# FiLM applied with tokens on partitions, h moved by DMA transposes instead of through TensorE

## The edit

FiLM is applied to y with tokens on partitions. The gain and shift of a unit are then rows that vary along the free axis: they are computed for all batches on 16 partitions, stored to a DRAM tensor, and each unit's pair of rows (2 x 512 floats) is fetched into gb with a load that broadcasts it to 128 partitions. VectorE does normalisation and FiLM in two passes (film_a: y less its mean, times gain, from PSUM; film_b: times 1/std, plus shift); ScalarE no longer passes over y before the tanh. SiLU and the split into halves keep tokens on partitions, in hhl, and four more DMA transposes a step build hT. TensorE has no transposes of y; each output product waits for its own tile's move. y and the output take the banks 6, 7, 5 and 3, one for each tile. The low halves of the first two key tiles come behind that of the first value tile in VectorE's stream, and those of the last two between the outputs. The last step's output uses the same code as the others. Queries, then values are still done four at a time, in three banks; the order is now a list.

```diff
-G, LNB, FS, FB, BK, BE = 0, 4, 8, 12, 16, 20
-NV = 28
+G, LNB = 0, 4
+NV = 8
 PRODUCTS = ((HI, HI), (HI, LO), (LO, HI))
-LAST = (0, 1, 2, 7)
+PLAIN = ("k0", "k1", "k2", "k3", "q0", "q1", "q2", "q3", "v0", "v1", "v2", "v3")
+YBANK = (6, 7, 5, 3)
...
+            def h_move(v, t):
+                n0 = count(sp, 4 * v + t + 1)
+                n1 = count(sp, 4 * v - 3 + t)
+                sp.wait_ge(s_rows, 16 * 4)
+                sp.wait_ge(pool_hlo, n0)
+                if reused(v, 1):
+                    sp.wait_ge(pe_o, n1)
+                elif t == 0:
+                    sp.wait_ge(pe_film, 8)
+                sp.dma_start_transpose(hT[:, :, :, P * t:P * t + P].rearrange("p a k n -> p (a k) n"),
+                                       hhl[:, t % 2].rearrange("p a n -> p (a n)")).then_inc(s_ht[t], 16)
+
+            def load_film_rows(v, L, b):
+                n = count(sp, 4 * v)
+                sp.wait_ge(s_fst, 16 * 2)
+                if reused(v, 1):
+                    sp.wait_ge(dve_fb, n)
+                sp.dma_start(gb[:, :, :].rearrange("p a n -> p (a n)"), film_d[L][bass.ds(b, 1), :].to_broadcast((P, 2 * D))).then_inc(s_gb, 16)
+
+            def film_vectors(L):
+                for i, name in enumerate(("fs", "fb")):
+                    sp.dma_start(frow[i], vec[L][name].rearrange("(a n) -> a n", a=1).to_broadcast((B, D))).then_inc(s_frow, 16)
+                for i in range(2):
+                    sp.dma_start(frow[2 + i], vec[L]["be"][D * i:D * i + D].rearrange("(a n) -> a n", a=1).to_broadcast((B, D))).then_inc(s_frow, 16)
...
+            def store_film_rows(L):
+                sp.wait_ge(dve_film, L + 1)
+                sp.dma_start(film_d[L], th[0:B, :, :].rearrange("p a n -> p (a n)")).then_inc(s_fst, 16)
+
+            def moves(u, rows, mask=None, side=None, x=None, out=None, tail=True):
...
                     x_move(u + 1, 3, side)
-                key_move(u, 0)
                 query_move(u, 0)
-                key_move(u, 1)
+                h_move(v, 0)
+                load_film_rows(u, *rows)
                 query_move(u, 1)
+                h_move(v, 1)
                 if x:
                     load_x(*x)
+                h_move(v, 2)
+                h_move(v, 3)
+                key_move(u, 0)
+                key_move(u, 1)
+                query_move(u, 2)
                 key_move(u, 2)
-                query_move(u, 2)
+                query_move(u, 3)
                 key_move(u, 3)
-                query_move(u, 3)
...
-                def h_lo(c):
-                    pool.wait_ge(act_hhi, 4 * v + c + 1)
-                    tt(hT[:, LO, c, :], zc(c), hT[:, HI, c, :], ALU.subtract).then_inc(pool_hlo, 1)
+                def h_lo(t):
+                    pool.wait_ge(act_hhi, 4 * v + t + 1)
+                    tt(hhl[:, t % 2, LO, :], yh[:, t, :], hhl[:, t % 2, HI, :], ALU.subtract).then_inc(pool_hlo, 1)
 
                 def y_std(t):
-                    pool.wait_ge(dve_yvar, 4 * v + t + 1)
+                    pool.wait_ge(dve_yag, 4 * v + t + 1)
+                    tt(yvar[:, t:t + 1], ymv[:, t, 1:2], c1(Bu[0], EPSY), ALU.add).then_inc(pool_yvar, 1)
+                    pool.wait_ge(pool_yvar, 4 * v + t + 1)
                     tt(yr_std[:, t:t + 1], yvar[:, t:t + 1], mhalf[:, 0:1], ALU.pow).then_inc(pool_ystd, 1)
-                    n = count(pool, 4 * v + t + 1)
-                    pool.wait_ge(s_rows, 16 * 12)
-                    pool.wait_ge(pool_ystd, n)
-                    pool.tensor_scalar(ynb[:, t:t + 1], ymv[:, t, 0:1], yr_std[:, t:t + 1], -1.0, ALU.mult, ALU.mult).then_inc(pool_ynb, 1)
...
+                if Bu:
+                    h_lo(0)
+                if A:
                     query_norm(1)
                     query_lo(1)
                 if "middle" in extra:
                     extra["middle"]()
                 if Bu:
-                    h_lo(0)
                     h_lo(1)
+                    h_lo(2)
                 if A:
                     query_norm(2)
                 if Bu:
-                    h_lo(2)
                     h_lo(3)
...
-                def y_norm(t):
-                    act.wait_ge(pool_ynb, 4 * v + t + 1)
-                    if t == 0 and reused(u, 2):
-                        act.wait_ge(pe_yt, 4 * v)
-                    elif t == 0:
-                        act.wait_ge(pe_film, 7)
-                    nc.scalar.activation(yh[:, t, :], ps[:, TAIL + (1 + t) % 3, :], ACT.Identity, bias=ynb[:, t:t + 1],
-                                         scale=yr_std[:, t:t + 1]).then_inc(act_yh, 1)
-
                 def query_exp(t):
                     act.wait_ge(dve_q, 4 * u + t + 1)
                     nc.scalar.activation(qf[:, t % 3, :], qf[:, t % 3, :], ACT.Exp, scale=c1(A[0], CQ)).then_inc(act_qe, 1)
 
-                def film_in(c):
-                    act.wait_ge(pe_yt, 4 * v + c + 1)
-                    if c == 0:
-                        act.wait_ge(pool_gh, v + 1)
-                        if not reused(u, 2):
-                            act.wait_ge(pe_ft, 2)
-                            act.wait_ge(pe_bias, 6)
-                    if reused(u, 2):
-                        act.wait_ge(pool_hlo, 4 * v)
-                    nc.scalar.activation(zc(c), ps[:, TR + c % 2, :], ACT.Identity, bias=ghs[:, 4 + c:5 + c],
-                                         scale=ghs[:, c:c + 1]).then_inc(act_z, 1)
-
-                def tanh(c):
-                    act.wait_ge(act_z, 4 * v + c + 1)
-                    if c >= 2 or reused(u, 2):
-                        act.wait_ge(dve_h, 4 * v + c - 1)
-                    nc.scalar.activation(th[:, c % 2, :], zc(c), ACT.Tanh, scale=c1(Bu[0], INV + FILM)).then_inc(act_th, 1)
-
-                def h_hi(c):
-                    act.wait_ge(dve_h, 4 * v + c + 1)
-                    if c == 0 and reused(u, 2):
-                        act.wait_ge(pe_o, 4 * v)
-                    elif c == 0:
-                        act.wait_ge(pe_film, 8)
-                    nc.scalar.activation(hT[:, HI, c, :], zc(c), ACT.Copy).then_inc(act_hhi, 1)
+                def tanh(t):
+                    act.wait_ge(dve_fb, 4 * v + t + 1)
+                    if t >= 2 or reused(u, 2):
+                        act.wait_ge(dve_h, 4 * v + t - 1)
+                    elif t == 0:
+                        act.wait_ge(s_fst, 16 * 2)
+                    nc.scalar.activation(th[:, t % 2, :], yh[:, t, :], ACT.Tanh, scale=c1(Bu[0], INV + FILM)).then_inc(act_th, 1)
+
+                def h_hi(t):
+                    act.wait_ge(dve_h, 4 * v + t + 1)
+                    if t >= 2:
+                        act.wait_ge(s_ht[t - 2], 16 * v + 16)
+                    elif reused(u, 2):
+                        act.wait_ge(s_ht[t + 2], 16 * v)
+                    else:
+                        act.wait_ge(pe_bias, 6 - t)
+                    nc.scalar.activation(hhl[:, t % 2, HI, :], yh[:, t, :], ACT.Copy).then_inc(act_hhi, 1)
 
...
+                tanh(0)
+                also("keys")
+                if A:
+                    k_hi(0)
+                    query_exp(0)
+                if N:
+                    x_next(3)
+                if A:
+                    k_hi(1)
+                tanh(1)
+                if A:
+                    query_exp(1)
+                also("query1")
+                if A:
+                    q_hi(0)
+                h_hi(0)
+                tanh(2)
+                if A:
+                    query_exp(2)
+                    q_hi(1)
+                h_hi(1)
+                tanh(3)
+                h_hi(2)
+                also("queries")
+                if A:
+                    query_exp(3)
+                    v_hi(0)
+                h_hi(3)
+                if A:
+                    q_hi(2)
+                    v_hi(1)
+                    k_hi(2)
+                    v_hi(2)
+                    q_hi(3)
+                    if not early:
+                        v_hi(3)
+                    k_hi(3)
...
             def film(L):
-                c0 = NV * L
-                dve.wait_ge(dve_fcopy, L + 1)
-
-                def column(j, n):
-                    return cols[:, c0 + j:c0 + j + n].rearrange("p (c e) -> p c e", e=1).to_broadcast((P, n, B))
-
-                f = film_t[:, :, :, :].rearrange("p a c b -> p (a c) b")
-                gain, shift = (tab[L][:, :, j:j + NC].rearrange("p b c -> p c b") for j in (4, 8))
-                link(tt(f, f, column(BE, NE), ALU.add))
-                stt(gain, f[:, 0:NC, :], 1.0, column(FS, NC), ALU.add, ALU.mult)
-                link(stt(shift, f[:, 0:NC, :], 1.0, column(FB, NC), ALU.add, ALU.mult))
-                link(tt(shift, shift, f[:, NC:NE, :], ALU.add))
-
-                stt(f[:, 0:NC, :], gain, -1.0, gain, ALU.mult, ALU.max)
-                link(stt(f[:, NC:NE, :], shift, -1.0, shift, ALU.mult, ALU.max))
```

(275 more changed lines are left out.)

315 lines of the change are left out of this document (134 added, 181 removed).

## What the kernel has to compute

```
...
        xn = _layernorm(x, norm_scale, norm_bias)
        q = xn @ Wq + bq
        k = xn @ Wk + bk
        v = xn @ Wv + bv
        mask = (src_mask == 1)[:, :, None]
        k = jnp.where(mask, -jnp.inf, k)
        v = jnp.where(mask, 0.0, v)
...
        q = jax.nn.softmax(q, axis=-1)
        k = jax.nn.softmax(k, axis=2)
        attn = jnp.einsum('bhse,bhsd->bhed', k, v)
        y = jnp.einsum('bhtd,bhed->bhte', q, attn)
        y = y.transpose(0, 2, 1, 3).reshape(B, T, D)
        emb_out = jax.nn.silu(emb) @ film_emb_W + film_emb_b
        scale, shift = jnp.split(emb_out, 2, axis=-1)
        h = _layernorm(y, film_norm_scale, film_norm_bias) * (1.0 + scale[:, None, :]) + shift[:, None, :]
        h = jax.nn.silu(h) @ film_out_W + film_out_b
        return x + h
```

## The kernel as it stood

| | us |
|---|---|
| median of 3 runs | 1786.09 (1785.26 to 1786.57) |
| the profiled execution | 1781.79 |
| its span in the profile | 1780.0 |
| PE busy in the span | 1650.6 (93%) |
| DVE busy | 1175.5 (66%) |
| POOL busy | 1019.5 (57%) |
| ACT busy | 970.9 (55%) |
| DMA queue q1 (the moves, loads and stores), share of 16 engines | 38.3% |

### Its profile

The page is one execution under the profiler, slowest core; times in us unless marked ns, Lnnn a source line. Parts: engine busy times, 40 slices in busy tenths (PEclk is TensorE's granted clock), DMA queues, the critical chain, the costliest instruction groups (busy, mean ns, idle before and its releaser), DMA issues.

```text
span 1780.0 us, 30642 instructions
## 1 busy us (share of the span) xinstructions
PE 1650.6 (93%) x9969; PEld 862.5 (48%) x9969; DVE 1175.5 (66%) x2435; ACT 970.9 (55%) x1606; POOL 1019.5 (57%) x1144
## 2 busy tenths in 40 slices
PE   3878749999999999999999999999999999999896
PEld 1334325555555555555555555555455555555453
DVE  2745837667666767676676667676677666666663
ACT  1332525666555555566665555556666555555652
POOL 2050476666566666666666666666566666665633
PEclk9989879999999999999999999999999999999998
DMA  8270314533434343434344243435343343533422
GB/s 257 72 189 13 71 48 78 123 77 85 94 71 107 70 118 64 119 77 110 75 91 100 59 112 71 114 68 124 77 93 90 78 105 60 123 66 87 78 32 64
DMA packets 440860, 160.53 MB, mean 90 GB/s; under 512 B 407694, under 2 KB 415942, under 8 KB 440828
## 3 DMA queue, kind: packets, MB, share of 16 engines
q1 hardware_dynamic: 434556, 151.75, 38.3%
q10 hardware_dynamic: 6272, 8.39, 1.4%
HBM read 42.64 MB, written 16.78 MB: 33 GB/s over the span
## 4 chain that ended last, share of the span: by engine, by line
PE 46%; issue 19%; POOL 16%; ACT 9%; DVE 7%; ACTq 1%; POOLq 1%; DMA 0%; DVEq 0%; SPq 0%
PE ps L1369 36%; PE ps L1424 5%; POOL qf L378 4%; POOL xh L378 3%; POOL yr_std L378 2%; ACT th L684 2%; PE ps L1442 2%; DVE Vs L1076 1%; PE ps L1328 1%; POOL qhl L378 1%; PE ps L1345 1%; ACT z L677 1%; ACT qf L666 1%; POOL ynb L492 1%; ACT Vs L708 1%
## 5 line engine op out<-in xcount | busy, mean ns | idle before, releaser
L1369 PE MATMUL ps<-wsp,xT 128*128 128x512 f16 x3072 | 695.2, 381 | 19.9 <-DVE Vs L1076 19.9
L1369 PEld LDWEIGHTS ps<-wsp,xT 128*128 128x128 f16 x3072 | 297.1, 98 | 365.2 <-DVE Vs L1076 34.2
L1369 PE MATMUL ps<-xT,wsp 128*128 128x512 f16 x1536 | 360.0, 385 | 32.5 <-DMA xT<-yh 27.5
L1369 PE MATMUL ps<-wsp,hT 128*128 128x512 f16 x1488 | 328.3, 380 | 5.6 <-ACT hT L692 4.4
L652 ACT ACTIVATE kf<-kf,nkmax 128x512 f32<-128x512 f32 x128 | 91.6, 716 | 319.5 <-DVE nkmax L1028 319.5
L1369 PEld LDWEIGHTS ps<-xT,wsp 128*128 128x128 f16 x1536 | 148.0, 99 | 197.3 <-issue 43.1
L1369 PEld LDWEIGHTS ps<-wsp,hT 128*128 128x128 f16 x1488 | 145.6, 98 | 183.5 <-ACT hT L692 5.4
L378 POOL TENSOR_TENSOR xr<-xin,bo 128x512 f32<-128x512 f32 x128 | 158.9, 1275 | 108.5 <-DVE xr L1094 55.3
L378 POOL TENSOR_TENSOR qhl<-qf,qhl 128x512 f16<-128x512 f32 x128 | 163.0, 1273 | 93.6 <-ACT qhl L716 93.6
L378 POOL TENSOR_TENSOR xh<-xh 128x512 f16<-128x512 f32 x120 | 139.4, 1162 | 129.8 <-ACT xh L624 127.5
L1076 DVE SCALAR_TENSOR_TENSOR Vs<-ps,vms,Vs 128x512 f16<-128x512 f32 x128 | 95.7, 748 | 165.0 <-ACT Vs L708 165.0
(11 more groups left out here) (162 smaller groups left out, 2196.8 us busy)
## 6 DMA issues: line engine op xcount, KB each, us to landing
xin<-in_x SPq DMA_DIRECT2D x16, 1024.0 KB, 5.0
out<-xr SPq DMA_DIRECT2D x64, 256.0 KB, 2.1
madd<-in_mask_BxS_ik SPq DMA_DIRECT2D x16, 256.0 KB, 3.2
madd<-in_mask_BxSx_fk SPq DMA_DIRECT2D x16, 256.0 KB, 3.2
Ks<-khl SPq DMA_TRANSPOSE x128, 3.1
qT<-qhl SPq DMA_TRANSPOSE x128, 3.2
xT<-xh SPq DMA_TRANSPOSE x120, 3.1
wsp<-in_L_cond_Wk ACTq DMA_DIRECT2D x1, 1024.0 KB, 7.1
```

Source lines behind the costliest of these rows:

```text
L1369: last = mm(ps[:, bank, :], stationary(a, k), moving(b, k), start=(n == 0), stop=(n == 11))
```

## Expected

TensorE was taken to set the pace, waiting on VectorE's first value low half. From 1786 us, +17 over 29 steps, +5 ahead of the loop and -6 at the end gave 1802 us, range 1755 to 1830.

## On the chip

The edit cost 5.4% of the run time.

The kernel after takes 1881.8 us (median of 4 runs, 1879.83 to 1884.78) against 1786.33 us before: a ratio of 1.054, with a 95% interval of 1.0518 to 1.0554. It is 95 us slower. The prediction had the direction, but its 1802 us and its range up to 1830 us were far too low.

What follows compares the result with a forecast made beforehand.

Steps and rivals of the forecast that it cites:

- 1.74 us of removed transposes: TensorE's steady loop: the sixteen transposes of y, two stretches of 0.87 us, leave each step.
- VectorE's stretch: First query eviction to first value tile's low half: work grows from 15.9 to 17.6 us, ending at 981.6 with ScalarE waits.
- The bound: Steady loop: TensorE sets the pace; its one wait, 0.48 us, ends with VectorE's low half of the first value tile.
- the five added passes: VectorE's stretch: one first FiLM pass, two second ones and two SiLU passes enter, 0.7 to 0.82 us each, 3.8 together.
- the forecast 49.9: Steady step in us, with the low half ending at 981.6 instead of 980.98; over 29 steps +17 us.
- The two ends: Outside the loop: FiLM rows through memory, some +5 us ahead; h tiles following one another into the last products, about -6.
- The way to the other side: Steady loop: low half ends 1.2 us earlier, step 48.2 us, kernel about 1755 us; chance of faster 0.26.

## Afterwards

### Why the prediction was wrong by a factor of six

The main cause of the 95 us: the FiLM passes on VectorE and the moves of h in the one DMA queue each set a limit of about 51 us a step, above the old step of 49.3, and the 1.74 us of removed transposes could not pay for either. In the loop the mean step went from 49.47 to 52.35 us, 80.5 of the 102.9 us by which the profiled span grew: 48.7 us of it stay when the moves of h are left out, and 31.8 us go with them. Two terms of the forecast failed: VectorE's stretch, the work that ends with the low half of the first value tile, was put 1.7 us too short, and the moves of h had no price. With two of VectorE's operations fed from PSUM and the moves of h left out (the products then use an old h) the kernel took 1775.3 us, 10 us below the kernel before beside it; with either alone it stayed at 1856.8 and 1843.1 us.

**The bound was right.** The prediction said that TensorE's last value product starts when VectorE has made the low half of the first value tile, and that the added passes fall in front of it. That is what the trace shows, with two more waits for VectorE at the two value products before. The transposes' 1.74 us did leave the step, and the waits for VectorE in the last three value products grew from 0.65 to 4.18 us.

**VectorE's stretch was forecast too short.** From the first query eviction to that low half it was summed as 17.6 us of work, with 0.5 us of waits for ScalarE on top, 18.1 in all; in a step of the loop looked at closely (from 945.86 us) it took 19.84 us, of which 0.90 were such waits. What was missing is almost wholly one thing: four tiny scalings of the query sums were carried over at their old duration. In a step of the kernel before they took 0.17, 0.56, 0.30 and 0.71 us, 1.74 us together; after 1.09, 1.03, 0.42 and 0.91, 3.45 us. Each began while GpSimd was inside a pass and ended within 0.03 us of it; before, three of the four did so too, but nearer the end of the pass. With the sums in PSUM the same scaling took 0.18 us. The other errors cancel: the waits were 0.4 us longer than forecast, and the five added passes, 3.8 us in the forecast, took 3.4, though one second FiLM pass among them took 1.17 us. The forecast also holds a slip: a stretch that starts 0.5 us after 962.64 and works for 17.6 us ends at 980.7, not at 981.1, so that by its own terms the step was 49.6 us and the sum some 10 us lower, farther still from what was measured. As the forecast stands, the slip makes up 0.4 of the missing 1.7 us, and a start that came 0.26 us later in the step than before, and not 0.5, another 0.2; 1.1 us are left.

The Trainium skill, "SBUF — State Buffer", section "Who interferes with whom", says that VectorE and GpSimd share a pair of SBUF ports that only one of them holds at a time, that a `tensor_scalar` can take it, and that an instruction with two inputs in SBUF contends with a GpSimd pass that reads SBUF. The runs agree: 0.86 us in SBUF against 0.18 us in PSUM for the scaling, 0.84 against 0.73 us for the second pass. The collisions cannot simply be subtracted: with only the query sums in PSUM, the second pass and SiLU grew to 0.93 and 0.91 us, TensorE's waits for VectorE fell by 23 us from 500 to 1600 us, its wait for the moved keys rose by 20, and the kernel gained 9 us. With the moves of h left out, the steady step was 51.0 us, and that is the 1.1 us a step above the forecast 49.9, some 31 us over 28 steps.

**The moves of h were taken to be free.** No term of the sum was for them, only the remark that the tiles of h would follow one another into the last products, at the end; in the loop the output products indeed never wait for h. The price came elsewhere. The four moves go through the same in-order queue, each 1.24 us of it, and the last of them waits there for GpSimd's low half. The key moves stood behind it: the first one started 41.2 us into the step, 2.4 us later than with the moves of h left out, so ScalarE waited 6.01 us to refill the key buffer, the value copies behind that in its stream came late, and the last key move landed after the next attention wanted it. Putting two key moves ahead of the last move of h, nothing else, took 31 us off (1850.9 us). Together these waits raise the steady step from 51.0 to 52.06 us and the loop's first from 57.3 to 60.1, 31.8 us in 28 steps. That the keys were so near to being late has a second cause, which the forecast did not name either: in the kernel before the first key move went out 26.5 us into the step, and without the moves of h it still goes out at 38.8, because the change makes the low halves of the keys only behind that of the first value tile. How much time that order costs, no run shows.

**The two ends were off as well.** Ahead of the loop +5 us was forecast, and it is +11.1. Of these, 9.8 were lost by the first attention (161.31 us against 151.53). The load of the second layer's first weight went out at 136.69 us instead of 123.10, since it stands in the queue behind the store of the FiLM rows and the reload of the FiLM vectors, and TensorE waited 4.0 us for it. From there to the loop only 1.4 us more were lost, though the last wait, for the x of the second layer, grew from 20.6 to 27.6 us. At the end -6 us was forecast and +11.2 measured: steps 30 and 31 went from 57.4 to 63.7 and from 50.0 to 54.8 us, and the last stretch, from the last attention on, took 38.4 instead of 38.2 us, where a gain had been forecast. In step 30 TensorE waited 14.6 us for the x of step 31, against 6.9; in the last stretch it waited 11.2 us for the first tile of h:

```profile
1865.22 13.25 PE L1445 MATMUL ps<-wsp,hT 128*128 128x512 f16 x48 [11.21 <-DMA hT<-hhl]
```

With the moves of h left out the end took 148.4 us instead of 156.9, so the moves account for 8.5 of the 11.2 us there, and for 1.8 of the 11.1 ahead of the loop (258.49 instead of 260.24 us). The rest is read from the traces only; part of it is the lower granted clock (0.75 against 0.87 in the last stretch), and no run tells the parts from one another.

**The way to the other side** that was named, ScalarE's relief and a lighter stretch on VectorE, came by half: the stretch's waits for ScalarE fell from 2.36 to 0.90 us, but its work grew by 3 us.

### What to carry to other kernels

When work is moved onto an engine that already ends the wait, price it with the durations it will have among its new neighbours: here tiny SBUF operations beside a busy GpSimd cost what was left of GpSimd's pass (0.86 us on average) and not their own time (0.18), and keeping them in PSUM avoided it. When a new transfer goes through an in-order queue, ask what stands behind it, above all behind a transfer that must still wait for its data; the tile that it carries may be in good time while another is late. And where one edit gives little, look which wait has grown in its place: here 25 and 39 us alone were 106 us together.

### What the runs showed of the hardware

- A VectorE scaling of 8 or 16 floats a partition took 0.86 us on average beside GpSimd's passes with its operands in SBUF, and 0.18 us with them in PSUM. In the step looked at, the end of each of the four coincides with that of a GpSimd pass (968.86 and 968.83 us for the first).
- The second FiLM pass, 128x512 with two such operands in SBUF, took 0.84 to 0.93 us on average there, and 0.73 us with one of them in PSUM. SiLU, also with two in SBUF, took 0.68 us in the kernel after, and 0.91 us when the query sums alone were moved to PSUM, so the same form cost more or less with what ran around it.
- A DMA transpose of a 128x1024 f16 tile held the issuing queue for 1.24 us and landed some 3.3 us after its issue. Four more a step brought q1's share of the 16 DMA engines from 38.3% to 50.0% (with the row loads), and the median time to landing only from 3.1 or 3.2 to 3.3 us: most of what the moves of h cost was their order in the queue (31 of 39 us came back with the order alone), not the load on the DMA engines.
